# Scores and values of an attention and expert loop in another order: one scores pair moved, the values a step later

### What does this kernel compute?

```python
xn = layernorm(x)                                   # x: (16, 2048, 1024)
q, k, v = (heads(xn @ W.T + b) for each of the three)   # 16 heads of 64
dots = einsum('bnih,bnjh->bnij', rope(q) * scale, rope(k))
attn = softmax(where(i < j, -100000.0, dots))
attention = merge(attn @ v) @ Wo.T + bo
weights = gated(softmax(xn @ gate_w + gate_b))      # 8 columns
ffn = sum(weights[:, e:e+1] * (xn @ expert_w[e] + expert_b[e]) for e in range(8))
return x + attention + ffn
```

### What was edited?

Three things. On TensorE, the second scores pair of a step's second slot no longer stands between the two halves of the expert work but after them, ahead of the scores that open the next step, and the values of a step's two slots are taken two steps later instead of one. The tiles for exponentials become five instead of three: four in Z and one in XT, which the loop doesn't use otherwise. On VectorE, a step's two evictions come first, then the division of a finished window (out_tokens), then the masks of both slots, where before the masks of a step's slots came ahead of its evictions.

```diff
     GN = group_numbers()
     SLOTS = slot_list()
 
+    def pt_pair(m, kp):
+
+        buf, o = (XT, 0) if m % 5 == 4 else (Z, m % 5 * 2048)
+        return buf[:, o + kp * 1024:o + kp * 1024 + 1024]
+
     def pt(m, kp, h):
-        o = ((m % 3) * 4 + kp * 2 + h) * 512
-        return Z[:, o:o + 512]
+        return pt_pair(m, kp)[:, h * 512:(h + 1) * 512]
 
     def x_tile(s, tt):
 
@@ -500,24 +504,24 @@
             t.wait_ge(s_ve, 32 * (s + 1))
             t.wait_ge(s_t4, 32 * (s + 1))
             t.wait_ge(s_wa, 2 * (s + 1))
-            scores(s, 0, 0)
             for j in range(NSLOT // 2):
                 m = 2 * j
                 fill = two_groups(s, j)
-                if m > 0:
-                    values(s, m - 2)
-                    values(s, m - 1)
+                if j > 0:
+                    scores(s, m - 1, 1)
+                scores(s, m, 0)
+                if j > 1:
+                    values(s, m - 4)
+                    values(s, m - 3)
                 scores(s, m, 1)
                 for _ in range(8):
                     next(fill)
                 scores(s, m + 1, 0)
-                scores(s, m + 1, 1)
                 for _ in range(8):
                     next(fill)
-                if m + 2 < NSLOT:
-                    scores(s, m + 2, 0)
-            values(s, NSLOT - 2)
-            values(s, NSLOT - 1)
+            scores(s, NSLOT - 1, 1)
+            for m in range(NSLOT - 4, NSLOT):
+                values(s, m)
             for kind, icol, e, tt in tail_steps(s):
                 if kind in ("moe", "wo"):
                     for _ in group(s, icol, e, tt):
@@ -634,8 +638,7 @@
             if kc >= 4 * win:
                 off = (kc - 4 * win) * 128
                 v.wait_ge(s_ex, 2 * (s * NSLOT + m) + kp + 1)
-                o = ((m % 3) * 4 + kp * 2) * 512
-                blk = Z[:, o:o + 1024].rearrange("p (h c) -> p h c", h=2)[:, :, off:off + 128]
+                blk = pt_pair(m, kp).rearrange("p (h c) -> p h c", h=2)[:, :, off:off + 128]
                 v.tensor_tensor(blk, blk, tri[:, :].rearrange("p (h c) -> p h c", h=2),
                                 op=ALU.mult).then_inc(s_mk, 1)
 
@@ -756,20 +759,17 @@
                               P[6][:, :].bitcast(BF16)[0:8, 0:1024]).then_inc(s_wa, 1)
 
             order = [(icol, e, tt) for icol in range(2) for e in range(8) for tt in range(NT)]
-            for m in range(NSLOT):
-                dc, win, ds = SLOTS[m]
-                if m > 0:
-                    for g in done_in(m - 1):
-                        evict(s, *order[g])
-                if ds == 0 and m > 0:
-                    pd, pw, _ = SLOTS[m - 1]
+            for j in range(NSLOT // 2):
+                for g in done_in(2 * j + 1):
+                    evict(s, *order[g])
+                pd, pw, pds = SLOTS[2 * j - 1] if j > 0 else (0, 0, 0)
+                if pds == 2 * pw + 1:
                     out_tokens(s, pd, pw)
-                mask(s, m, 0)
-                mask(s, m, 1)
-                if s == 0 and moment_slot(m) is not None:
-                    moments(1, moment_slot(m))
-            for g in done_in(NSLOT - 1):
-                evict(s, *order[g])
+                for m in (2 * j, 2 * j + 1):
+                    mask(s, m, 0)
+                    mask(s, m, 1)
+                    if s == 0 and moment_slot(m) is not None:
+                        moments(1, moment_slot(m))
             out_tokens(s, NP - 1, NWIN - 1)
             for kind, icol, e, tt in tail_steps(s):
                 if kind == "moe":
```

### What does the profiler show before the change?

How to read it: one execution, slowest core, us unless ns; L and a number is a source line. 1 busy time by engine, 2 the same in 40 slices (tenths; PEclk the granted TensorE clock), 3 DMA queues, 4 the chain that set the end, 5 groups by cost and what they waited for, 6 DMA issues and landing times.

```text
span 1816.7 us, 40645 instructions; the slowest of 8 cores (1811.0 to 1816.7 us)
## 1 busy us (share of the span) xinstructions
PE 1731.8 (95%) x15346; PEld 879.7 (48%) x15346; DVE 819.3 (45%) x1618; ACT 899.9 (50%) x1522; POOL 192.3 (11%) x188
## 2 busy tenths in 40 slices
PE   4999999999999999999999999999999999999999
PEld 2434455555555554444444444555555555554444
DVE  5677434443444434553216782334333343334443
ACT  5422377777777771204311325777777777520000
POOL 0366200000000000000004660000000000000000
PEclk9999999999999999999999999999999999999999
DMA  8545601111116315152623544111111261222133
GB/s 257 94 89 116 162 2 37 36 37 25 36 36 179 79 25 140 24 93 46 201 103 105 116 93 128 25 25 25 25 25 25 45 184 31 62 80 47 25 97 134
DMA packets 53561, 141.51 MB, mean 78 GB/s; under 512 B 9472, under 2 KB 9728, under 8 KB 46720
## 3 DMA queue, kind: packets, MB, share of 16 engines
q0 software_dynamic: 7776, 50.74, 16.1%
q1 hardware_dynamic: 45600, 88.19, 15.1%
HBM read 147.68 MB, written 25.17 MB: 95 GB/s over the span
## 4 chain that ended last, share of the span: by engine, by line
PE 82%; issue 6%; DVE 6%; DMA 2%; SPq 1%; ACT 1%; POOL 1%; DVEq 0%; POOLq 0%; ACTq 0%
PE P L373 32%; PE P L353 24%; PE P L470 9%; PE P L306 6%; DVE s_R L612 5%; PE P L402 4%; PE P L424 3%; SPq L1004 1%; PE P L437 1%; DMA s_kT<-s_R 1%; PE P L348 1%; DMA s_gws<-gw 1%; PE P L328 1%; PE P L291 1%; DVE s_st L551 0%
## 5 line engine op out<-in xcount | busy, mean ns | idle before, releaser
L877 ACT ACTIVATE s_Z<-P,s_negm 128x512 bf16<-128x512 f32 (+3 forms) x1280 | 688.9, 627 | 228.3 <-PE P L402 228.3
L373 PE MATMUL P<-s_w,s_xnT 64*128 64x512 bf16 x5120 | 609.3, 376 | 42.4 <-DVE s_R L612 36.9
L612 DVE SCALAR_TENSOR_TENSOR s_R<-P,s_wcol,s_R 128x512 f32<-128x512 f32 x512 | 369.4, 748 | 561.9 <-PE P L373 371.6
L373 PEld LDWEIGHTS P<-s_w,s_xnT 64*128 64x128 bf16 x5120 | 272.2, 94 | 308.7 <-issue 110.2
L353 PE MATMUL P<-s_w,s_xnT 128*128 128x512 bf16 x1536 | 339.8, 379 | 2.3 <-DVE s_R L612 2.3
L353 PEld LDWEIGHTS P<-s_w,s_xnT 128*128 128x128 bf16 x1536 | 147.8, 98 | 175.8 <-issue 6.3
L470 PE MATMUL P<-s_xnT,s_w 128*128 128x512 bf16 x1024 | 226.9, 379 | 5.2 <-DVE s_R L698 4.3
L402 PE MATMUL P<-s_qo,s_kT 64*128 64x512 bf16 (+3 forms) x1280 | 203.0, 347 | 2.9 <-DVE s_aug L755 2.0
L424 PEld LDWEIGHTS P<-s_vh,s_Z 128*128 128x128 bf16 x4352 | 140.8, 97 | 67.7 <-issue 67.6
L470 PEld LDWEIGHTS P<-s_xnT,s_w 128*128 128x128 bf16 x1024 | 97.4, 98 | 132.4 <-issue 20.1
L424 PE MATMUL P<-s_vh,s_Z 128*128 128x65 bf16 x4352 | 160.1, 193 | 0.0
(11 more groups left out here) (90 smaller groups left out, 790.1 us busy)
## 6 DMA issues: line engine op xcount, KB each, us to landing
s_w<-wex POOLq DMA_DIRECT2D x36, 1024.0 KB, 9.0
s_R<-x SPq DMA_DIRECT2D x64, 256.0 KB, 5.1
s_kT<-x SPq DMA_DIRECT2D x16, 512.0 KB, 5.3
s_w<-wqk POOLq DMA_DIRECT2D x8, 1024.0 KB, 9.9
s_kT<-s_R SPq DMA_DIRECT2D x128, 64.0 KB, 2.0
s_qo<-s_R SPq DMA_DIRECT2D x128, 64.0 KB, 2.1
part<-s_R SPq DMA_DIRECT2D x32, 256.0 KB, 3.3
s_kT<-part SPq DMA_DIRECT2D x32, 256.0 KB, 6.6
```

What stands on the lines that cost most here:

```text
L373: return t.matmul(P[tt % 2][:, 0:512], xnT[lo:lo + 64, fc * L + tt * 128: fc * L + (tt + 1) * 128], W[ld % 2][lo:lo + 64, fc * 512:(fc + 1 ...
L612: v.scalar_tensor_tensor(a, bank[:, 0:512], wcol[:, tt * 8 + e: tt * 8 + e + 1], a, op0=ALU.mult, op1=ALU.add).then_inc(s_ac, 1)
L877: a = sc.activation(pt(m, kp, h)[:, off:512], P[2 + kp * 2 + h][:, off:512], AF.Exp, bias=negm[:, c:c + 1])
```

### How long did it take before?

| what | value |
|---|---|
| time, median of 3 runs | 1818.81 us (1817.89 to 1819.76) |
| the profiled execution's own time | 1818.27 us |
| its span, slowest core | 1816.7 us (cores 1811.0 to 1816.7) |
| granted TensorE clock | 1.000 on all cores |
| PE busy | 1731.8 us, 95% |
| DVE busy | 819.3 us, 45% |
| ACT busy | 899.9 us, 50% |
| exponentials, L877, ACT | 688.9 us, idle before them 228.3 us, all of it for scores (L402) |
| expert matmuls in the loop, L373, PE | 609.3 us, idle before them 42.4 us, 36.9 us of it for evictions (L612) |
| scores, L402, PE | 203.0 us, idle before them 2.9 us |
| values, L424, PE | 160.1 us, no idle time before them |

### What was predicted before the run?

TensorE was taken to bound the loop of 80 steps per batch; 14 us gained over 160 steps, less about 1.5 us at each batch's loop end, with a little for a shorter release, gave 11 us less: 1807 us, range 1793 to 1819 us.

### What happened to the run time?

The edit cost 0.72% of the run time.

The changed kernel takes 1832.25 us (median of 4 executions, 1831.07 to 1832.79), the kernel before 1818.82 us: a ratio of 1.0072, 95% interval 1.0059 to 1.0084, 13.4 us slower.

What follows compares the result with a forecast made beforehand.

Steps and rivals of the forecast that it cites:

- the wait: Gap: last scores wait until ScalarE has read the moved pair's banks, starting at 1.91 us, expert pairs at 2.13 us.
- the saving that was to pay for it: Middle: moving one of two scores pairs into the gap saves 0.22 us per step, 35 us over 160 steps.
- VectorE's evictions bound the gap before: Gap: expert pairs need banks VectorE empties; about 0.29 us is wait, and with VectorE alone bounding it stays 1.91 us.
- a full step behind a full one would gain 0.02 us, and one behind a diagonal step 0.16 to 0.20 us: Net gain per step by the step before: about 0.02 us behind full scores, 0.16 to 0.20 us behind diagonal.
- the longer lag of the values costs 1.5 us in each loop: End of each batch's loop: four blocks of values left, masks behind the last evictions, about 1.5 us back.
- The strongest way to the other side: ScalarE wait 0.2 us longer than estimated in 96 gaps behind full scores, costing 19 us, ending near 1826 us.
- the same three terms: Over both loops: 21 us more in the gaps, 35 us less in the middle, 3 us more at loop ends.

### Why was the prediction wrong?

The prediction was 1807 us, 11 us faster; the kernel became 13.4 us slower. In what follows the gap is the stretch of scores and values between the expert work of two steps, and the middle is the stretch of scores between the two halves of a step's expert work.

The main cause is that the move buys a wait for ScalarE in the gap and gets back less than half of its own work in the middle. The moved scores pair opens the gap, the gap's last scores need its two banks, and they start 1.91 us behind the opening, when ScalarE has read them: that lengthens the gap by 0.16 to 0.22 us in 96 of 160 steps, 18 us. The middle shrinks by some 0.11 us in 96 steps, 10 us. The ends of the two loops cost another 4 us. With the moved pair's exponentials cut to 128 columns the changed kernel took 1809.39 us instead of 1832.25 us, while the same cut left the loop of the kernel before as it was (459.4 us against 459.5 us). The prediction had the wait; the step that failed is the saving that was to pay for it.

- **That VectorE's evictions bound the gap before, at 1.91 us, and would hide one more pair.** Right. With ScalarE's wait taken away the gap was 1.89 us with the added pair in it.
- **That the last scores would start 1.91 us behind the opening of the gap, and the expert pairs at 2.13 us, behind a step of full scores.** Right to the hundredth: 1.91 and 2.13 us in the trace, 2.07 us where the last scores are 384 wide. The release, put at 0.15 us, is there too: in the rows below two exponentials end at 526.68 + 1.27 = 527.95 and the scores that waited for them begin at 528.10. The Trainium skill (Perfetto Trace Analysis, section Per-engine timelines) says that the reported end of a ScalarE instruction is the acknowledgement of its last write, and that the semaphore update reaches the other engines only after that; the 0.15 us agree with it.

```profile
526.68 1.27 ACT L877 ACTIVATE s_Z<-P,s_negm 128x512 bf16<-128x512 f32 x2 [0.80 <-PE P L406]
...
528.10 0.34 PE L406 MATMUL P<-s_qo,s_kT 64*128 64x384 bf16 x2 [0.59 <-ACT s_Z L877]
```

- **That moving one pair out of the middle saves 0.22 us, half of the 0.44 us of two pairs, in each of 160 steps, 35 us in all.** Wrong, and this step turned the sign: it was some 0.11 us in each of 96 full steps and nothing in the 64 diagonal ones, 10 us. Two things were off. In a diagonal step the moved pair is only 128 columns wide, so that even by the prediction's own measure (0.22 us for 512 columns) it is worth 0.05 us. And the middle doesn't get shorter than 0.33 us, whether the kernel has one pair there that is 512 wide, one that is 256 wide, or a 256 and a 128 wide one. With the middle pair issued twice the changed kernel took 1841.64 us, 0.10 us for each of 96 full steps: the second pair's price, measured by itself. What holds the middle at 0.33 us is most likely a semaphore of TensorE itself, told in the last section. The trace of the kernel before had the sign of it: in a diagonal step its middle holds a 256 and a 128 wide pair, 0.16 us of work at the prediction's measure, and takes 527.55 - 527.22 = 0.33 us.

```profile
527.22 0.35 PE L402 MATMUL P<-s_qo,s_kT 64*128 64x256 bf16 x4
...
527.55 1.90 PE L373 MATMUL P<-s_w,s_xnT 64*128 64x512 bf16 x16
```

- **That a full step behind a full one would gain 0.02 us, and one behind a diagonal step 0.16 to 0.20 us.** A full step behind a full one lost 0.11 us: 0.22 us more in the gap, 0.11 us less in the middle. A diagonal step behind a full one lost 0.16 us, a full step behind a diagonal one gained 0.11 us, and one diagonal step behind another stayed the same. In a loop of 80 steps that is 24 x 0.22 + 24 x 0.16 us more in the gaps and 48 x 0.11 us less in the middle, 3.8 us more. The loops of the changed kernel are 3.9 and 4.9 us longer than those of the kernel with the same lag and the old scores order (466.0 and 462.1 us, 465.9 and 461.0 us).
- **That the longer lag of the values costs 1.5 us in each loop.** Right in kind, a little too small. With the scores put back and the lag, the five tiles and VectorE's new order kept, the kernel took 1823.77 us against 1819.65 us, 4.1 us more, 1.9 us of it behind the opening of the last step in the first loop and about as much in the second. There stand one more set of values, 1.1 us, and a wait of 0.8 us for the masks behind the last evictions.
- **The strongest way to the other side,** a ScalarE wait 0.2 us longer than estimated and 1826 us, wasn't the one: that wait was as estimated, and the return for it was missing.

Added up over both loops: 18 us more in the gaps, 10 us less in the middle, 4 us more at the loop ends, some 12 us of the 13.4 us measured. The rest isn't tied to one place. The prediction had 21, 35 and 3 us for the same three terms.

### What carries over to other kernels?

Before work is moved from one stretch to another, look for a place in the trace where the stretch already runs with less in it, and read the kernel for what else the stretch waits for: the saving by the last piece of a group (here 0.11 us) isn't the group's length divided by its pieces (0.22 us). When producers and consumers share two sets of banks, write down for every use the time from the use before to its release (here 0.50 us to ScalarE's start, 1.26 us for two exponentials, 0.15 us to TensorE) and keep that much other work of TensorE between the two; the old order had a half of expert work, 1.72 us and more, between them. A longer lag is paid at the end of each loop, with the work that it leaves uncovered there.

### What did the runs show that was not expected?

The middle has a floor. The first weight load of the expert work that follows begins 0.30 us after the first scores matmul, whether one pair of scores stands there (541.55 and 541.85 in the changed kernel) or two (538.68 and 538.98 in the kernel before). The expert matmuls start 0.33 us behind the first scores for one pair and 0.43 to 0.44 us for two, though in longer runs a pair of 512 columns starts each 0.215 us (eight in 1.72 us). The row of the lone pair shows 0.40 us, that of two pairs 0.61 us: the difference of rows would also have misled. The Trainium skill (Perfetto Trace Analysis, section Tensor Engine Instruction) says that a matmul's reported end is computed and not observed. Here the rows last longer than the time between their starts.

The floor isn't the price of a lone pair. In the gap, the last scores are a lone pair too, and the expert pairs follow 0.22 us later (539.61 and 539.83), or 0.16 us later where it is 384 wide (528.10 and 528.26). What differs is in the kernel: the second half of the expert work adds to the same banks as the first, and TensorE waits for its own first half.

```python
            ...
                if fc == NFC - 1:
                    mb.then_inc(s_hf, 1)
                yield

            t.wait_ge(s_hf, s * NSLOT // 2 + j + 1)
```

In the trace of the changed kernel this is an instruction of its own, once in each of the 160 steps (duration in ns, lowest, median and highest):

```profile
L389 PEldq EVENT_SEMAPHORE  x160: 51/51/51, 228.4 to 1587.1; - x160
```

The last matmul of the first half starts 0.20 us before the first scores of the middle. Its update of s_hf stands 0.39 us behind its start, the wait follows 0.03 us later and lasts 0.05 us, the weight load starts 0.03 us after it and the expert matmul 0.03 us after that: together 0.53 us, or 0.33 us behind the scores. So it is in 160 of 160 steps of the changed kernel, and in 158 of 160 of the kernel before. Two pairs of 512 columns keep TensorE at work past that moment, so that there the wait is hidden; one pair doesn't, and leaves 0.11 us of it open. The rows put this idle time down to "issue", and a sum of waits by what ended them misses it. No run took the wait for s_hf out, so that it makes the floor is read from the traces and not shown by an experiment.
